# Mixing, adding and building one-hots once a turn instead of once a half turn

**Profiler page.** How to read it: one execution, slowest core, us unless ns; L and a number is a source line. 1 busy time by engine, 2 the same in 40 slices (tenths; PEclk the granted TensorE clock), 3 DMA queues, 4 the chain that set the end, 5 groups by cost and what they waited for, 6 DMA issues and landing times.

```text
span 6452.2 us, 111272 instructions
## 1 busy us (share of the span) xinstructions
PE 4978.8 (77%) x26408; PEld 4002.2 (62%) x26409; DVE 3902.6 (60%) x10762; ACT 1579.5 (24%) x3108; POOL 3958.4 (61%) x4190
## 2 busy tenths in 40 slices
PE   6776666887778778888799987767677667776998
PEld 4665555777777677777645546666665555665455
DVE  4222224777777677777766655565555666665776
ACT  1111112333333333333300022333333233333001
POOL 6777777777777677777600017777776777776000
PEclk8777777889999898888899988788878888787999
DMA  3222222444444444444488743444443333334564
GB/s 92 61 65 67 65 67 80 137 135 136 137 136 135 123 132 132 134 132 133 137 293 283 272 157 92 96 94 96 97 96 88 93 93 92 92 92 102 160 192 139
DMA packets 695050, 799.31 MB, mean 124 GB/s; under 512 B 307814, under 2 KB 582485, under 8 KB 694597
## 3 DMA queue, kind: packets, MB, share of 16 engines
q0 software_dynamic: 133952, 275.45, 17.8%
q10 hardware_dynamic: 481717, 270.72, 14.2%
q1 hardware_dynamic: 79184, 250.97, 11.8%
HBM read 529.43 MB, written 277.57 MB: 125 GB/s over the span
## 4 chain that ended last, share of the span: by engine, by line
POOL 51%; issue 22%; PE 18%; DMA 5%; DVE 2%; ACTq 0%; ACT 0%; POOLq 0%; DVEq 0%; SPq 0%
POOL bulk L635 51%; PE sum L979 7%; DMA bulk<-h_table,srcT_i 5%; PE mixed L979 3%; PE fill L979 3%; PE sum L1062 2%; PE mixed L1072 1%; PE iota_ps L1100 1%; PE lin L923 0%; PE lin L1101 0%; PE lin L996 0%; ACTq L675 0%; DMA bulk<-adjacency_w 0%; PE iota_ps L1097 0%; DVE hT L1506 0%
## 5 line engine op out<-in xcount | busy, mean ns | idle before, releaser
L635 POOL DMA_INDIRECT bulk<-h_table,srcT_i x3328 | 3155.0, 948 | 1691.0 <-issue 980.7
L1062 PE MATMUL sum<-bulk 128*128 128x128 f32 x8320 | 1620.3, 319 | 1132.0 <-DMA bulk<-h_table,srcT_i 797.9
L1062 PEld LDWEIGHTS sum<-bulk 128*128 128x128 f32 x8320 | 1275.4, 213 | 1418.8 <-DMA bulk<-h_table,srcT_i 982.4
L1304 DVE TENSOR_TENSOR acc<-mixed,acc 128x16 f32 x4160 | 726.5, 175 | 1850.7 <-PE mixed L1072 1361.2
L766 ACT ACTIVATE bulk<-sum 128x512 f32<-128x512 f32 x1040 | 621.2, 597 | 2340.5 <-PE sum L1062 2220.7
L1072 PE MATMUL mixed<-bulk,mix_w 128*128 128x128 f32 x4992 | 891.0, 342 | 96.2 <-ACT bulk L766 83.6
L635 POOL DMA_INDIRECT bulk<-in_x_dram,srcT_i x832 | 788.4, 948 | 280.5 <-issue 267.3
L1072 PEld LDWEIGHTS mixed<-bulk,mix_w 128*128 128x128 f32 x4992 | 842.1, 252 | 160.5 <-issue 157.1
L1288 DVE TENSOR_TENSOR bulk<-iota_ps,keyT 128x512 f32<-128x512 f32 x1040 | 669.6, 686 | 264.9 <-issue 234.9
L1072 PE MATMUL mixed<-bulk,rel_w 128*128 128x128 f32 x3328 | 698.5, 377 | 115.1 <-ACT bulk L766 115.1
L1072 PEld LDWEIGHTS mixed<-bulk,rel_w 128*128 128x128 f32 x3328 | 624.4, 280 | 174.3 <-issue 167.5
(11 more groups left out here) (234 smaller groups left out, 3614.1 us busy)
## 6 DMA issues: line engine op xcount, KB each, us to landing
adjacency_w<-bulk ACTq DMA_DIRECT2D x416, 392.0 KB
bulk<-adjacency_w SPq DMA_DIRECT2D x147, 896.0 KB, 4.5
adjacency_n<-bulk ACTq DMA_DIRECT2D x416, 196.0 KB
bulk<-adjacency_n SPq DMA_DIRECT2D x147, 448.0 KB, 3.9
bulk<-h_table,srcT_i POOLq DMA_INDIRECT x3328, 2.5
bulk<-adjacency_w SPq DMA_DIRECT2D x49, 448.0 KB, 4.2
bulk<-in_x_dram,srcT_i POOLq DMA_INDIRECT x832, 2.5
h_table<-rows ACTq DMA_DIRECT2D x50, 256.0 KB, 2.9
```

The source lines that it names most:

```text
L635: nc.gpsimd.indirect_dma_start(out=rows_in[:, s, :], out_offset=None, in_=rows_of[:, :], in_offset=bass.IndirectOffsetOnAxis(ap=srcT_i[:, ...
L1062: last = nc.tensor.matmul(SUM[q % 2][:, t * KEYS:(t + 1) * KEYS], rows_in[:, 4 * q + t, :], onehot[:, 4 * q + t, :], start=True, stop=True)
L1304: nc.vector.tensor_tensor(acc[:, at], MSG[h][:, s * WIN:(s + 1) * WIN], acc[:, at], ALU.add).then_inc(added[s], 1)
```

**Old kernel.**

| | before |
|---|---|
| median of the runs | 6447.43 us |
| profiled execution, own time | 6453.97 us |
| its span | 6452.2 us |
| mean granted TensorE clock | 0.853 |
| TensorE matmuls busy | 4978.8 us (77%) |
| TensorE weight loads busy | 4002.2 us (62%) |
| VectorE busy | 3902.6 us (60%) |
| ScalarE busy | 1579.5 us (24%) |
| GpSimd busy | 3958.4 us (61%) |
| chain that ended last: GpSimd, issue, TensorE, DMA | 51%, 22%, 18%, 5% |

**Reference program.**

```python
# three layers of this form (W_r = sum_b coef[r,b] * bases[b]), then layernorm
hs = h[src]; c = coef[etype]
m = c[:, 0:1] * (hs @ bases[0])
for b in range(1, bases.shape[0]):
    m = m + c[:, b:b + 1] * (hs @ bases[b])
agg = jax.ops.segment_sum(m, dst, num_segments=h.shape[0])
h = jax.nn.relu(agg + h @ loopw + bias) + h_prev
# one weighted mean layer, then layernorm
msgs = x[col] * edge_weight[:, None]
agg = segment_sum(msgs, row) / clip(segment_sum(edge_weight, row), 1.0)
h = concat([x, agg]) @ W.T + b
# two layers of this form, then layernorm
xt = jnp.einsum('nd,rde->rne', x, W)
x = relu(segment_sum(xt[rel, src], dst) + x @ SW + b)
# one unweighted mean layer, then layernorm
```

**Modification.** TensorE sums both halves of a turn and then mixes all 16 tiles in eight matmuls of 256 columns, in place of two times eight of 128. There is one `messaged` signal a turn, and VectorE does its 16 adds after it. VectorE builds the one-hots (and, where the layer fills, the operands of the fills) of both halves a turn ahead, before the adds of this turn; before, those of half 1 were built in the turn that used them. Of the fills, two that stood within and behind the mix of half 0 now stand behind its sums.

```diff
@@ -760,7 +758,8 @@
                         keep_lists(0)
 
                     def evacuate_half(h, k, between=None):
-                        act.wait_ge(messaged[h], k + 1)
+                        if h == 0:
+                            act.wait_ge(messaged, k + 1)
                         for q in (2 * h, 2 * h + 1):
                             act.wait_ge(summed[q], k + 1 + q % 2)
                             act.activation(
...
@@ -1052,7 +1050,7 @@
 
                         this, following = pe.snap(k + 1), pe.snap(k + 2)
                         landed = pe.snap(i * 16 + (GATHER_PASS * r + 16))
-                        taken = [pe.snap(k * 2 + (h + 2)) for h in range(2)]
+                        taken = pe.snap(k * 2 + 2)
                         for h in range(2):
                             for q in (2 * h, 2 * h + 1):
                                 pe.wait_ge(onehot_ready[q], this)
@@ -1064,17 +1062,20 @@
                                 last.then_inc(summed[q], 1)
                                 if between:
                                     between(h, q % 2)
-                            pe.wait_ge(evacuated[2 * h + 1], following if h else this)
-                            pe.wait_ge(added[HALF - 1], taken[h])
-                            for n in range(N_RELS):
-                                if between and n == N_RELS // 2:
-                                    between(h, 2)
-                                last = nc.tensor.matmul(MSG[h][:, 0:HALF * WIN], W[:, n, :],
-                                                        sums[:, h, n, :, :].rearrange("p t v -> p (t v)"),
-                                                        start=(n == 0), stop=(n == N_RELS - 1))
-                            last.then_inc(messaged[h], 1)
-                            if between:
-                                between(h, 3)
+                            if between and h == 0:
+                                between(0, 2)
+                                between(0, 3)
+                        pe.wait_ge(evacuated[3], following)
+                        pe.wait_ge(added[HALF - 1], taken)
+                        for n in range(N_RELS):
+                            if between and n == N_RELS // 2:
+                                between(1, 2)
+                            last = nc.tensor.matmul(MIXED[:, 0:RING * WIN], W[:, n, :],
+                                                    sums[:, :, n, :, :].rearrange("p h t v -> p h (t v)"),
+                                                    start=(n == 0), stop=(n == N_RELS - 1))
+                        last.then_inc(messaged, 1)
+                        if between:
+                            between(1, 3)
                 else:
                     pe.wait_ge(x_kept, 2 + CHUNKS * NORM_BEFORE[l])
                     pe.wait_ge(rows_ready, 4 + CHUNKS * l)
@@ -1289,20 +1290,21 @@
                                                 keyT[:, bass.ds(i * RING + 4 * q, 4)].unsqueeze(2).broadcast_to(each),
                                                 ALU.is_equal).then_inc(onehot_ready[q], 1)
 
-                def adds(h, i, k):
+                def adds(i, k):
                     _, starts = nc.values_load_multi_w_load_instructions(
-                        window[0:1, bass.ds(i * RING + HALF * h, HALF)], engines=[DVE], min_val=0, max_val=NP - WIN,
+                        window[0:1, bass.ds(i * RING, RING)], engines=[DVE], min_val=0, max_val=NP - WIN,
                         skip_runtime_bounds_check_because="starts are destinations, held to NP - WIN on the chip")
-                    earlier, this = dve.snap(k * 2 + (h + 2)), dve.snap(k * 2 + (h + 3))
-                    dve.wait_ge(messaged[h], k + 2)
-                    for s in range(HALF):
-                        if s:
-                            dve.wait_ge(added[s - 1], this)
+                    counts_of = [dve.snap(k * 2 + (h + 2)) for h in range(3)]
+                    dve.wait_ge(messaged, k + 2)
+                    for s in range(RING):
+                        h, place = s // HALF, s % HALF
+                        if place:
+                            dve.wait_ge(added[place - 1], counts_of[h + 1])
                         else:
-                            dve.wait_ge(added[HALF - 1], earlier)
+                            dve.wait_ge(added[HALF - 1], counts_of[h])
                         at = bass.ds(starts[s], WIN)
-                        nc.vector.tensor_tensor(acc[:, at], MSG[h][:, s * WIN:(s + 1) * WIN], acc[:, at],
-                                                ALU.add).then_inc(added[s], 1)
+                        nc.vector.tensor_tensor(acc[:, at], MIXED[:, s * WIN:(s + 1) * WIN], acc[:, at],
+                                                ALU.add).then_inc(added[place], 1)
 
                 def mark_steps():
 
@@ -1459,23 +1461,21 @@
 
                     def opened(p):
 
-                        onehots(0, 0, dve.snap(count(P, p, r, 0)))
-                        if layer["fills"] and p is more:
-                            fill_at(0, 0)
+                        for h in range(2):
+                            onehots(h, 0, dve.snap(count(P, p, r, 0)))
+                            if layer["fills"] and p is more:
+                                fill_at(0, h)
                         dve.wait_ge(acc_set, 2 + CHUNKS * (r + 1))
 
                     def turn(i, k, filling=False):
-                        onehots(1, i, k)
-                        if filling:
-                            fill_at(i, 1)
-                        adds(0, i, k)
                         with dve.If(i < TURNS - 1):
                             following = nc.s_assert_within(i + 1, min_val=1, max_val=TURNS - 1,
                                                            skip_runtime_bounds_check_because="the condition above")
-                            onehots(0, following, k + 1)
-                            if filling:
-                                fill_at(following, 0)
-                        adds(1, i, k)
+                            for h in range(2):
+                                onehots(h, following, k + 1)
+                                if filling:
+                                    fill_at(following, h)
+                        adds(i, k)
 
                     def turn_filling(i, k):
                         turn(i, k, True)
```

More of the change, by code:

```diff
@@ L368, in build @@
         MIXED = bank("mixed")
-        MSG = [MIXED[:, h * HALF * WIN:(h + 1) * HALF * WIN] for h in range(2)]
         LIN = [bank("lin0"), bank("lin1")]
@@ L390, in build @@
         evacuated = [sem(f"evacuated{q}") for q in range(4)]
-        messaged = [sem(f"messaged{h}") for h in range(2)]
+        messaged = sem("messaged")
         added = [sem(f"added{s}") for s in range(HALF)]
@@ L535, in _ @@
                     more_slices = slices_of(sp)
-                for h in range(2):
-                    sp.wait_ge(messaged[h], sp.snap(P * (REL_BEFORE[l] * TURNS) + 1))
-                    apart(sp)
+                sp.wait_ge(messaged, sp.snap(P * (REL_BEFORE[l] * TURNS) + 1))
+                apart(sp)
                 def restored():
@@ L875, in _ @@
                 pe.sem_inc(summed[q], 1)
-            for h in range(2):
-                pe.sem_inc(messaged[h], 1)
+            pe.sem_inc(messaged, 1)
             pe.sem_inc(filled, 8)
```

**After the run.** Change in run time: +0.45%.

| | before | changed |
|---|---|---|
| median of the runs | 6445.43 us (8 runs) | 6473.83 us (8 runs) |
| ratio of changed to before | | 1.0045, 95% interval 1.0034 to 1.0056 |
| profiled execution, own time / span | 6453.97 / 6452.2 us | 6480.06 / 6478.2 us |
| mean granted TensorE clock | 0.853 | 0.804 |
| instructions | 111,272 | 101,846 |

What follows compares the result with a forecast made beforehand. The prediction took GpSimd's gathers as the bound, leaving only the five relational layer ends to pay: longer mixes and adds, less 3 us hidden, 19 to 25 us, about 23, giving 6,470 us, range 6,456 to 6,482.

Steps and rivals of the forecast that it cites:

- Nothing to gain in mid-layer: Within relational layers: fewer weight loads and earlier one-hots buy nothing; a whole turn's mix (7 us) fits half a turn's gathers (10 us).
- The five layer ends: End of each relational layer, where nothing is gathered: all 16 tiles mixed and added after the last gather, about 23 us.
- The mix doubles: Last mix of each relational layer: 3.79 to about 7.1 us at the slow clock, 2.2 to 4.2 at the fast.
- The adds: Last adds of each relational layer: 2.32 to about 4.7 us, less 1.5 us each after layers 1 and 4, partly hidden.
- the sum: Layer ends: mixing five times 2.0 to 3.3 us, adds five times 2.35, less 3: 19 to 25, about 23.
- The way to the other side: After each layer's opening, GpSimd's second half released 2 to 4 us sooner: 6,435 us; faster by over 0.2%: 0.05.

**Why the prediction was right.**

Main cause: GpSimd's gathers pace the relational layers at 1.25 us each, and the change lengthens what runs while nothing is gathered. Before, half of a turn's mix and adds ran under the gathers of the other half; now all of it follows the last gather, at the end of each of the five relational layers and ahead of one serial step in layer 0. With the last turn of each of the five layers alone taken back to halves the kernel took 6450.5 us instead of 6473.8, and with the first turns of layer 0 taken back as well, 6442.4, against 6446.0 for the kernel before.

- **Nothing to gain in mid-layer.** The step said that a whole turn's mix fits under half a turn's gathers and that fewer weight loads and earlier one-hots are worth nothing. Right: 768 gathers in 960 us before and 769 after. With the one-hots a turn ahead alone the kernel took 6447.9 us, and with 246 of 260 turns still merged, 6442.4, against 6446.0 for the kernel before.
- **The five layer ends, forecast 23 us.** Right in place and in size: taking the last turns back gave 23.4 us, and in the traces the five ends grew by 24.3.
- **The mix doubles, 2.0 to 3.3 us each, 10 to 16.5 in all.** Right in direction, uneven in its parts. In the traces the five last mixes, with the fills within them, grew by 1.5, 0.8, 2.3, 1.9 and 2.7 us, 9.2 in all. At the end of layer 0 it was 3.79 to 5.31 us, less than the 7.1 forecast: the level of the clock must have risen within it, for the same mix took 6.55 us at 214 us and 3.72 at 239 us. At the end of layer 1 it was 4.2 to 5.0, because in the kernel before half of this mix ran mostly at the slow level and not, as forecast, at the fast one. With the mix put back in halves and the adds left together the kernel took 17.7 us less than the changed one, about 3 of them at 230 us, so 14.6 at the ends. Why that is 5 us more than the mixes grew is not shown; a single end scatters by up to 2 us.
- **The adds, 2.35 us each, less 1.5 us twice, 8.75 in all.** About right. With only the adds merged the kernel was 10.1 us over the one before, 2.3 of them at 230 us, so 7.8 at the layer ends by the medians; in the traces these ends grew by 10.6. After layers 1 and 4, 1.1 and 0.8 us of the adds were hidden where 1.5 was taken off.
- **What the sum left out.** The sum counted five serial points; layer 0 holds a sixth. VectorE counts edge slices after the adds of its turn, TensorE waits for that before it sums again, and the gathers wait for TensorE: 6.3 us idle instead of 0.9 at 230 us. In the timeline of before it stood as a gather that waited 0.86 us for a sum; that the gathers had no slack left there was readable. This accounts for 28.4 us having been measured and not 23. The time came nearer than the loss, by luck: 6,470 was forecast from 6,447 for the kernel before, which took 6,445.4 beside the changed one.
- **The way to the other side**, that the second half's gathers are released sooner because TensorE sums half 1 before it mixes anything, did not count. The sums of half 1 did end sooner in the first turn of layer 0, at 51.6 us instead of 53.7, but no gather waited for them: the eight gathers of the other half, released at 50.5 and 49.9 us, keep GpSimd busy for the next 10 us. In layers 2, 4 and 5 the gathers hardly waited for sums in either kernel.

Left open: how the 23 us at the layer ends divide between the mix and the adds, within some 5 us.

**What to carry to other kernels.**

Merging two half-steps into one removes instructions, but also the overlap between the halves, and that overlap is paid for wherever the pipeline drains: look for every drain, a place where the next work cannot begin before the last is done (layer ends, and also one-time serial steps within a layer), multiply the length of one half-step by their number, and set this against what the steady state gives back, which is nothing when another engine paces it. If the merged form is wanted for the steady state, keep the last turn before each drain in halves: here five turns of 260 carried 23 of 28 us. A shorter wait of an engine off the chain (1,361 to 345 us here) is not a gain.

**What the runs showed of the hardware.**

Mixing once a turn lowered the granted clock: inside layer 4 it fell from 0.82 to 0.69 when the mix went from sixteen matmuls of 128 columns a turn to eight of 256 behind the sums of the whole turn, and with the mix in halves again it was 0.82. Such values are means between the two levels of 1.2 and 2.4 GHz. In layers 1 and 2 it fell by 0.01 and 0.02 only (0.91 to 0.90, 0.90 to 0.88). TensorE is busy for 719 us of 960 in layer 4 instead of 677, with a fifth fewer records.

What lowers it was not tested. In layer 0 of the changed kernel the sums are fed two records at a time, with 0.4 to 0.9 us of waiting for a gather between them, in one long row of such pieces ahead of the mix. The clock falls within this row: two records take 0.50 us at 513.0 us and 0.80 at 514.2, and the mix behind it starts at the slow level (2.07 us for its first four records). The Trainium skill, on the page "TensorE: Matmul & The Clock Gate", section "HAM oscillation — how this bites in real kernels", says that waits for transfers between short groups of matmuls let the gate throttle the engine again. Its example waits some 3 to 5 us for each transfer, several times as long as here, so it describes the pattern and not this case.

Inside a layer the lower clock cost nothing that could be measured, 6442.4 us at 0.805. Where nothing is gathered the level does count: eight records of the last mix of layer 1 in the kernel before took 1.91 us mostly at the slow level and the next eight 1.15 at the fast one.

At equal clock the merged mix itself is a little cheaper: 3.72 us for eight matmuls of 256 columns at 239 us in the changed kernel, against twice 2.05 us for eight of 128 (at 238 us in the kernel before), both at the fast level. That is 0.4 us a turn, under the gathers.
